# Query stacks of batches 1 to 3 turned by DMA transposes instead of TensorE transposes with ScalarE copies

## The edit

Batch 0 keeps its TensorE turns. For batches 1 to 3 the two turns and their copies are gone. SP waits instead until the batch's query parts are written and issues two transposing transfers, one for each 128 queries: each takes the 128 x 1024 bf16 of `q_wide` and writes it turned into all 8 pairs of the stack. The first max scores of a batch wait until both have landed; before, those of groups 0 and 2 each waited for their own half. The shift turns stay.

```diff
@@ misc_ops
-            if b + 1 < B:
-                ops += {(1, 3, "b"): [("turn", 2 * b + 2)], (3, 3, "a"): [("turn", 2 * b + 3)]}.get(at, [])
@@ sync
+            def turn_q(b):
+
+                sp.wait_ge(qp_ok, b)
+                for t in range(QT):
+                    sp.dma_start(q_st[b][:, :, P * t:P * (t + 1)], q_wide[b % 2][:, t].rearrange("p h w -> p (h w)"),
+                                 transpose=True).then_inc(q_turned[b], 16)
...
                 load_mask(b)
+                turn_q(b - 1)
                 if b == B - 1:
                     load_w(3)
                 swap_halves(b - 1)
...
             load_w(4)
+            turn_q(B - 1)
             load_w(5)
@@ max_scores
                     elif g == 0:
                         pe.wait_ge(k_stacked[b], 16 * CG * SLOTS)
-                    if g % 2 == 0:
-                        pe.wait_ge(q_ok, 2 * b + g // 2 + 1)
+                        pe.wait_ge(q_turned[b], 16 * QT)
```

More of the change, by code:

```diff
@@ L222, in build @@
         mt_ok, ms_in = sem("mt_ok"), sem("ms_in")
+        q_turned = sems("q_turned", B)
         kp_chain, kp_ok = sem("kp_chain"), sem("kp_ok")
@@ L1104, in max_scores @@
                             pe.wait_ge((k0_half, q0_half)[g], 1)
+                        if g % 2 == 0:
+                            pe.wait_ge(q_ok, g // 2 + 1)
                     elif g == 0:
                         pe.wait_ge(k_stacked[b], 16 * CG * SLOTS)
-                    if g % 2 == 0:
-                        pe.wait_ge(q_ok, 2 * b + g // 2 + 1)
+                        pe.wait_ge(q_turned[b], 16 * QT)
                 for c in groups:
```

## What the kernel has to compute

```python
q = query.reshape(N, Lq, H, D)          # query is layernorm(x); key and values are the context
energy = jnp.einsum('nqhd,nkhd->nhqk', q, k)
energy = jnp.where(mask == 0, jnp.float32(-1e+20), energy)
attn = jax.nn.softmax(energy / np.float32(np.sqrt(D)), axis=3)
out = jnp.einsum('nhqk,nkhd->nqhd', attn, v).reshape(N, Lq, H * D)
return out @ W_out.T + b_out
...
x = x + _L0_xattn_ref(ctx_1024, ctx_1024, _layernorm(x, axis=-1), mask_Bx1xSxS2_ik1, L0_xattn_W_out, L0_xattn_b_out)
x = x + _L0_ffn_ref(_layernorm(x, axis=-1), ...)   # y = sum over the top 2 of 8 experts, plus the shared expert
```

## Where the time went without the edit

| What | Value |
|---|---|
| Median of 3 runs | 217.92 us (217.78 to 218.1) |
| The profiled execution | 217.62 us, span 215.8 us |
| PE busy | 200.4 us (93%) |
| DVE busy | 164.1 us (76%) |
| ACT busy | 144.9 us (67%) |
| POOL busy | 131.7 us (61%) |
| Chain that ended last | PE 68%, DVE 21%, issue 4%, ACT 3%, DMA 2% |
| DVE row maxima (L819) | 128 of 687 ns; 12.2 us idle before them, 11.8 us of it until PE L1116 |
| ACT query copies (L418) | 8, median 1007 ns |
| PE granted clock | 0.996 |

### One profiled run, no edit

The page is one execution under the profiler, slowest core; times in us unless marked ns, Lnnn a source line. Parts: engine busy times, 40 slices in busy tenths (PEclk is TensorE's granted clock), DMA queues, the critical chain, the costliest instruction groups (busy, mean ns, idle before and its releaser), DMA issues.

```text
span 215.8 us, 5605 instructions
## 1 busy us (share of the span) xinstructions
PE 200.4 (93%) x2166; PEld 126.3 (59%) x2166; DVE 164.1 (76%) x420; ACT 144.9 (67%) x181; POOL 131.7 (61%) x219
## 2 busy tenths in 40 slices
PE   1899899999999999999999999999989999999992
PEld 0564345454554544554544454788868888888871
DVE  4999988988798888987879901578986648667673
ACT  4772678888788797778886869469445445656541
POOL 6067996789797967936415800587804656567740
PEclk9999999999999999999999999999999999999998
DMA  6745993654008320040000003321004411422003
GB/s 195 224 99 95 284 332 127 173 98 173 3 28 235 93 90 3 0 125 6 0 3 3 0 6 103 121 49 49 2 6 147 166 53 28 142 83 66 0 0 97
DMA packets 14858, 18.91 MB, mean 88 GB/s; under 512 B 1456, under 2 KB 9456, under 8 KB 14832
## 3 DMA queue, kind: packets, MB, share of 16 engines
q1 hardware_dynamic: 14224, 18.17, 28.9%
q10 hardware_dynamic: 608, 0.39, 0.7%
HBM read 14.59 MB, written 0.56 MB: 70 GB/s over the span
## 4 chain that ended last, share of the span: by engine, by line
PE 68%; DVE 21%; issue 4%; ACT 3%; DMA 2%; POOL 0%; DVEq 0%; ACTq 0%
PE ps L1197 28%; PE ps L1182 15%; DVE junk L819 13%; PE ps L1116 8%; PE ps L1167 4%; PE ps L1153 4%; PE ps L1069 2%; DMA vN<-in_ctx 2%; PE ps L1061 2%; DVE g_p L983 1%; PE ps L1079 1%; DVE prob L978 1%; DVE k_st L983 1%; PE ps L1089 1%; PE ps L1073 1%
## 5 line engine op out<-in xcount | busy, mean ns | idle before, releaser
L819 DVE CUSTOM_DVE_ANT_0 junk<-ps,mask_b 128x512 bf16<-128x512 f32 x128 | 82.5, 687 | 12.2 <-PE ps L1116 11.8
L488 ACT ACTIVATE prob<-ps 128x1024 f32<-128x1024 f32 x64 | 65.5, 1026 | 21.8 <-PE ps L1167 21.7
L751 POOL TENSOR_TENSOR prob<-prob 128x512 f32<-128x512 f32 x32 | 44.6, 1412 | 38.2 <-ACT prob L506 28.5
L1116 PE MATMUL ps<-k_st,q_st 51*64 51x512 bf16 x256 | 42.9, 391 | 5.5 <-DVE rmax L819 0.8
L1197 PE MATMUL ps<-xn_p,w_p 128*128 128x512 f32 x168 | 42.8, 398 | 0.0
L1153 PE MATMUL ps<-q_st,k_st 51*64 51x256 bf16 x512 | 41.9, 278 | 0.0
L1197 PEld LDWEIGHTS ps<-xn_p,w_p 128*128 128x128 f32 x168 | 30.8, 188 | 6.9 <-issue 0.4
L1182 PE MATMUL ps<-prob,v_st 128*32 128x256 f32 x512 | 34.1, 385 | 0.2 <-ACT prob L488 0.2
L1116 PEld LDWEIGHTS ps<-k_st,q_st 51*64 51x64 bf16 x256 | 13.8, 104 | 25.7 <-issue 11.5
L506 ACT ACTIVATE prob<-ps 128x1024 f32<-128x1024 f32 x17 | 17.5, 1029 | 16.6 <-PE ps L1197 14.7
L1167 PE MATMUL ps<-mask_t,identb 64*64 64x512 bf16 x128 | 24.7, 377 | 0.0
(11 more groups left out here) (139 smaller groups left out, 334.5 us busy)
## 6 DMA issues: line engine op xcount, KB each, us to landing
prob<-comb_dram SPq DMA_DIRECT2D x16, 256.0 KB, 3.2
w_raw<-in_ffn SPq DMA_DIRECT2D x9, 384.0 KB, 3.5
k_st<-k_part SPq DMA_DIRECT2D x36, 64.0 KB
mask_i<-in_mask SPq DMA_DIRECT2D x4, 512.0 KB, 5.0
mask_ti<-in_maskT SPq DMA_DIRECT2D x4, 512.0 KB, 5.6
mask_s<-mask_t SPq DMA_DIRECT2D x8, 128.0 KB, 2.9
vN<-in_ctx SPq DMA_DIRECT2D x1, 768.0 KB, 8.7
kT<-in_ctxT SPq DMA_DIRECT2D x1, 512.0 KB, 8.8
```

The costliest lines, as they stand in the source:

```text
L488: nc.scalar.activation(prob[n % 2][:, u].rearrange("p j q -> p (j q)"), ps[:, bank:bank + 2, :].rearrange("p a q -> p (a q)"), ACT.Exp, sc ...
L751: G.tensor_tensor(own, own, cb[k % 3], ALU.mult).then_inc(scaled_ok, 1)
L819: V.tensor_tensor_reduce(out=junk[:, c, :], in0=ps[:, max_bank(n, w, c), :], in1=mask_b[:, QT * b + t, :], scale=1.0, scalar=LOWEST, op0=A ...
L1116: ins = T.matmul(ps[half:half + RG, max_bank(n, w, c), :], rows(q_st, b, c)[:, 2 * g + i, P * t + half:P * t + half + RG], rows(k_st, b, c ...
```

## On the chip

New time over old: 1.0234, so slower.

The changed kernel takes 223.69 us (median of 4 runs, 221.87 to 225.71) against 218.01 us before (217.78 to 218.12, 4 runs). The ratio is 1.0234, with a 95% interval of 1.0205 to 1.0262: slower. It is not the ratio of the two medians, because the run of 225.71 us counts as slow and is left out of it. The profiled execution shown here is the longest of the four, 225.71 us with a span of 223.9 us and a mean granted clock of 0.985; the shortest, 221.87 us, had a granted clock of 1.000, so not everything in this trace is in every run. PEld in the lines is TensorE's weight loads.

The account below looks back on a forecast made before the run. The prediction took TensorE to set the pace in the attention of batches 0 to 2, VectorE close behind. From 217.9 us it took 2 us for removed turns and added 7.3 us of waits: 223.2 us, range 215.9 to 231 us.

Parts of the forecast that it names:

- The deadline: First max scores of batches 1 to 3: the whole stack must have landed 3.0, 4.6 and 4.6 us after its parts are complete.
- the second half: At the first max scores of batches 1 to 3: nothing later gives back the time TensorE stands, 7.3 us in all.
- The landing: Two transposes of 256 KB per batch: 6.5 us from ready parts to landing taken as likeliest.
- the term: TensorE standing for late stacks at batches 1, 2 and 3: 3.5, 1.9 and 1.9 us, 7.3 us in all.
- bounds of 3.5 and 9 us: Landing of a batch's transposes: about 3.5 us if overlapping at a plain transfer's rate, 9 us if moved in 256-byte pieces.
- its upper bound: Moving a batch's transposes: 2048 pieces of 256 bytes at 70 ns on 16 engines take 9 us.
- The saving of 2 us: Six TensorE turns removed, 0.55 us each, 3.3 us; about 2 us counted as gained because VectorE is busy there too.
- the sum: Whole kernel: 217.9 - 2 + 7.3, about 223.2 us; chance of slower 0.68.
- the way to a faster kernel: Transposes overlap at plain rate, landing 3.5 us after parts; only batch 1 stands, 0.5 us; about 216.4 us; faster 0.25.

## Afterwards

### Why the time was forecast well and two steps behind it were not

The main cause of the slowdown (218.0 to 223.7 us, ratio 1.0234) is that TensorE, which works in a fixed order, stands for query stacks that the transposing transfers deliver too late; where the granted clock falls behind the longest wait, that is paid on top. In the profiled execution, the longest of the four, the waits are 3.43 us at batch 1 and 1.61 us at batch 2, 5.0 in all, and the work after the first took 5.82 us at a clock of 0.51 where it takes 3.40 at full clock, 2.4 us more. With batch 1 alone turned by transfers the kernel took 221.15 us against 217.58, with batches 2 and 3 alone 219.08. With the same transfers issued beside the TensorE turns, and waited for by nothing but the writers of their buffers, it took 217.89 us, so neither their traffic nor their time in the queue is the main cause.

1. **The deadline was read rightly.** The forecast took from the trace before that the parts of a stack are complete 3.0 us (batch 1) and 4.6 us (batches 2 and 3) before its first use, and that a stand there is not made up later. The kernel with batches 2 and 3 alone confirms the second half to a tenth: a wait of 1.5 us, a loss of 1.5 us.

2. **The landing, put at 6.5 us for every batch, was near for two and too long for one.** Measured from complete parts to the second landing it was 6.2 us (batch 1), 6.0 us (batch 2) and 4.5 us (batch 3). So the waits were 3.4, 1.6 and 0 us instead of 3.5, 1.9 and 1.9: the term was put at 7.3 us and measured 5.0. That two of the three were near is in part luck: 6.5 us was chosen between bounds of 3.5 and 9 us with no row that led to it, the loads ahead of batch 1's transposes were not in it, and in other kernels with the same loads ahead batch 1's stack landed after 4.9 to 6.6 us. The pieces are small, as the forecast supposed (packets under 512 bytes rose from 1456 to 7792, 1056 for each transfer), but its upper bound priced them at 70 ns, the mean of all packets. They cost far less: the main queue's packet time rose from 28.9% of 16 x 215.8 us to 32.6% of 16 x 223.9 us, 170 us for 6336 packets, 27 ns each. What is left is in series: the second transfer is issued only when the first has been, 1.3 us later, and lands 3.2 us after its own issue began.

3. **The saving of 2 us was wrong; it is zero.** The forecast took 0.55 us of TensorE for each turn and counted 2 of 3.3 us as gained. With the turns left out and nothing in their place the kernel took 217.54 us against 217.58. The trace shows why: around a turn VectorE is busy for 2.38 of 2.41 us with row maxima and the normalization, and without the turn the weight loads of the max scores wait 0.8 us for those maxima where they waited 0.4. So TensorE had the turn's time to spare. A busy share of 93% against 76% over the whole span hid that the two are level in this stretch.

4. **The fall of the clock was not foreseen.** It adds 2.4 us in the profiled execution. With 22 idle matmuls in the wait the clock stayed at 0.996 or above in all four runs, the matmuls behind the wait ran at full speed, and the median was 222.31 us. What it costs over the runs is not shown: the changed kernel took 221.87 us at a granted clock of 1.000 and 223.36 to 225.71 us at 0.982 to 0.992, but with the idle matmuls the runs still spread from 221.33 to 223.15 us. The fall goes with a late stack of batch 1, though not in every run: over the kernels in which TensorE stands idle for it, 10 of 13 runs had a clock of 0.992 or less, and over all others whose clock was recorded, the kernel before among them, 5 of 54. The Trainium skill, in "TensorE: Matmul & The Clock Gate", section "HAM oscillation — how this bites in real kernels", describes this: a wait for a transfer sends TensorE back to the slower clock, so that the next stretch starts cold. The trace agrees, with 0.51 behind a wait of 3.43 us; behind the wait of 1.61 us the matmuls kept their 0.40 us.

5. **So the sum came out near (223.2 forecast, 223.69 measured) by luck, because the errors cancelled.** Its terms were +7.3 and -2; in the profiled execution, which is 8.1 us longer than the one before, they were +5.0 for the waits, +2.4 for the clock and 0 for the turns. Over the runs, batch 1 alone cost 3.6 us and batches 2 and 3 alone 1.5, 5.1 together. The forecast saw the way to a faster kernel in a landing 3.5 us after the parts; it failed on the series, as even undisturbed the two transfers took 4.5 us, and on the turns, which gave nothing back.

Why batch 1 was the latest is shown in part. With two weight loads and a mask load, 1.28 MB, moved behind its transposes, the landing came after 4.6 us; with them ahead it came after 4.9 to 6.6 us in four traces. The Trainium skill, in "Advanced Engine Details and Errata", section "X-Bar Transpose (TRN2)", says that on this chip transpose DMAs are as fast as regular ones. For the landing of a single undisturbed transfer the traces agree, 3.2 us from issue to landing for 256 KB either way. For the rate they do not, and the measurement decides: two transposes moved 187 GB/s with the transfer engines full, where the loads of the kernel before moved 394 GB/s with the engines full (30.89 to 33.30 us).

Open: batch 2's second transpose landed 4.4 to 4.6 us after its issue in every trace that has it, batch 3's after 3.1 to 3.4 us, with no load of the kernel ahead of either. And the kernel with the loads moved should have been about 1.5 us faster and was 0.3 us, within the noise; its three longer runs show lower clocks, but they are not traced, and neither is why the clock would fall behind a shorter wait.

### What to carry to other kernels

Before work is moved from a busy engine to a transfer, read the stretch it sits in and not the share of the span: if a second engine fills that stretch too, the move gains nothing, here 0.0 us for six turns. Then set the time from the last input to the first use (3.0 and 4.6 us) against issue plus landing of the whole series of transfers (4.5 us alone, 4.9 to 6.6 us behind loads). A miss on the engine that sets the pace is paid in full, and behind the longest one here it was paid again at the lower clock.

### What the runs showed of the hardware that was not expected

A transposing transfer between two SBUF buffers, 128 x 1024 in bf16, holds the SP queue for 1.3 us to issue, where a plain load of 512 KB takes 0.43 us; behind batch 1's loads the second one held it for 2.7 us. It moves in about 1056 packets of some 250 bytes, at 27 ns each by the rise of the packet time over the whole run and 21 ns by the stretch below (2.8 us of 16 engines for 2108 packets). It lands 3.2 us after its issue when nothing is ahead. While the two of batch 3 moved, the transfer engines were full at 187 GB/s, in this answer for the stretch from 96.4 to 99.2 us after:

```profile
DMA packets 2108, 0.52 MB, mean 187 GB/s; under 512 B 2108, under 2 KB 2108, under 8 KB 2108
...
q1 hardware_dynamic: 2108, 0.52, 99.8%
```

The granted clock was lower in some executions of a kernel than in others, with the same work: 219.86 us at 0.998 and 221.79 us at 0.988 for the kernel with batch 1 alone. It happened without any late stack too: the kernel before took 218.66 us at 0.990 once in 19 runs of 217.47 to 218.66 us.
